# A transformer layer with experts: the second queue of expert blocks runs down from expert 7, fewer weights are cast through DRAM, and the end of attention is written out by hand

## The diff under test

- The two bfloat16 weight copies in DRAM hold experts 1 to 6 only: 96 casts in place of 112, seven after each of thirteen residuals and five after the fourteenth.
- Odd slots take the sorted blocks from the last one down, so that they begin at expert 7. The weights of expert 7 are cast straight into SBUF, half of its first matrix before the end of attention, the rest after the gather of the first rows. Slots past the number of blocks get no rows and no weight change.
- The pipeline's last three iterations (15 to 17) are written out by hand in an order of their own on every engine. Chunk 15's residual uses the buffer `xln`, which is loaded as soon as chunk 15 has been normalized for attention. The weights of expert 0 are issued in iteration 14, ahead of the scatter of chunk 12, and the last modulation weights and half of expert 7's first matrix ahead of the scatter of chunk 13.
- The gate's spread into `gbc` moves from before slot 0 into slot 0, and uses another PSUM bank; `hT2a` moves from the space of `xln` to that of `xres`, and waits for the stores of `y`.
- Pieces of the loop become functions (`residual`, `scatter_rows`, `scores`, `route`, `rank`, and on VectorE `add_out`, `top2`, `normalize2` and others) with the instructions that stood there.

```diff
-NPRE = 56
+NPRE = 48
...
-    w1b_d = nc.dram_tensor("w1b", [7168, 2048], BF16).ap()
-    w2b_d = nc.dram_tensor("w2b", [7168, 2048], BF16).ap()
+    w1b_d = nc.dram_tensor("w1b", [6144, 2048], BF16).ap()
+    w2b_d = nc.dram_tensor("w2b", [6144, 2048], BF16).ap()
...
-        hT2 = [at("hT2a", 2048, BF16, o_xln)[0], at("hT2b", 2048, BF16, o_ez)[0]]
+        hT2 = [at("hT2a", 2048, BF16, o_xres)[0], at("hT2b", 2048, BF16, o_ez)[0]]
...
+                sp.wait_ge(v_xn, NCH)
+                sp.dma_start(out=xln, in_=x_d[15 * 128:16 * 128, :]).then_inc(d_xl, 16)
+                sp.wait_ge(p_x1, 30)
+                sp.dma_start(out=y_d[14 * 128:15 * 128, :], in_=xres).then_inc(d_yst, 16)
+                sp.wait_ge(p_x1, 32)
+                sp.dma_start(out=y_d[15 * 128:16 * 128, :], in_=xln).then_inc(d_yst, 16)
...
+                def first_w1(q, js=range(4)):
+                    for j in js:
+                        r0 = 7168 * q + j * 256
+                        g.dma_start(out=w1q[q][:, j * 4096:(j + 1) * 4096].rearrange("p (c n) -> p c n", c=2),
+                                    in_=w1_d[r0:r0 + 256, :].rearrange("(p c) n -> p c n", c=2)).then_inc(d_w1f[q][j], 16)
+
+                def first_w2(q):
+                    for j in range(4):
+                        r0 = 7168 * q + j * 256
+                        g.dma_start(out=w2q[q][:, j * 4096:(j + 1) * 4096].rearrange("p (c n) -> p c n", c=2),
+                                    in_=w2_d[r0:r0 + 256, :].rearrange("(p c) n -> p c n", c=2)).then_inc(d_w2f[q][j], 16)
...
-                for i in range(1, 18):
+                def residual(c, hf):
+                    xr = xres if c < 15 else xln
+                    g.wait_ge(v_m, 2 * c + hf + 1)
+                    g.tensor_tensor(out=xr[:, hf * 512:(hf + 1) * 512],
+                                    in0=xr[:, hf * 512:(hf + 1) * 512], in1=tmp,
+                                    op=ALU.add).then_inc(p_x1, 1)
+
+                def scatter_rows(c):
+                    g.wait_ge(v_idx, c + 1)
+                    for t in range(2):
+                        k = 2 * (c % 2) + t
+                        g.indirect_dma_start(
+                            out=rows_d, out_offset=bass.IndirectOffsetOnAxis(posi[:, k:k + 1], 0),
+                            in_=row[c % 2].bitcast(I32), in_offset=None).then_inc(d_sc[c % 2], 16)
+
+                for i in range(1, 15):
                     O, Rr = i - 1, i - 2
-                    if i == 15:
+                    g.wait_ge(d_xr, 16 * (O + 1))
+                    residual(O, 0)
+                    residual(O, 1)
+                    precast((i - 1) * 7, min(i * 7, 2 * NPRE))
+                    if i == 14:
                         g.wait_ge(t_k, 32)
-                        for j in range(4):
-                            g.dma_start(out=w1q[0][:, j * 4096:(j + 1) * 4096].rearrange("p (c n) -> p c n", c=2),
-                                        in_=w1_d[j * 256:(j + 1) * 256, :].rearrange("(p c) n -> p c n", c=2)).then_inc(d_w1f[j], 16)
+                        first_w1(0)
                         g.wait_ge(t_v, 64)
-                        for j in range(4):
-                            g.dma_start(out=w2q[0][:, j * 4096:(j + 1) * 4096].rearrange("p (c n) -> p c n", c=2),
-                                        in_=w2_d[j * 256:(j + 1) * 256, :].rearrange("(p c) n -> p c n", c=2)).then_inc(d_w2f[j], 16)
-                    if has(O):
-                        g.wait_ge(d_xr, 16 * (O + 1))
-                        for hf in range(2):
-                            g.wait_ge(v_m, 2 * O + hf + 1)
-                            g.tensor_tensor(out=xres[:, hf * 512:(hf + 1) * 512],
-                                            in0=xres[:, hf * 512:(hf + 1) * 512], in1=tmp,
-                                            op=ALU.add).then_inc(p_x1, 1)
-                    if i <= 14:
-                        precast((i - 1) * 8, i * 8)
+                        first_w2(0)
                     if has(Rr):
-                        g.wait_ge(v_idx, Rr + 1)
-                        for t in range(2):
-                            g.indirect_dma_start(
-                                out=rows_d, out_offset=bass.IndirectOffsetOnAxis(posi[:, 2 * (Rr % 2) + t:2 * (Rr % 2) + t + 1], 0),
-                                in_=row[Rr % 2].bitcast(I32), in_offset=None).then_inc(d_sc[Rr % 2], 16)
-                    if i == 15:
-                        g.wait_ge(a_Sb, 8 * 15)
-                        for k in range(8):
-                            g.dma_start(out=mst3[k],
-                                        in_=wmod_d[k * 128:(k + 1) * 128, 5120:6144]).then_inc(d_m3, 16)
+                        scatter_rows(Rr)
+                g.wait_ge(a_Sb, 8 * 15)
+                for k in range(8):
+                    g.dma_start(out=mst3[k],
+                                in_=wmod_d[k * 128:(k + 1) * 128, 5120:6144]).then_inc(d_m3, 16)
+                g.wait_ge(t_g, 64)
+                first_w1(1, range(2))
+                g.wait_ge(d_xr, 16 * 15)
+                residual(14, 0)
+                residual(14, 1)
+                g.wait_ge(d_xl, 16)
+                residual(15, 0)
+                scatter_rows(13)
+                residual(15, 1)
+                scatter_rows(14)
+                scatter_rows(15)
 
...
-                weights_end = g.to_reg(3583)
+                weights_end = g.to_reg(3071)
...
-                g.wait_ge(t_g, 64)
-                for j in range(4):
-                    gather_w1(1, j)
+                first_w1(1, range(2, 4))
                 g.wait_ge(t_out, 32)
-                for j in range(4):
-                    gather_w2(1, j)
+                first_w2(1)
...
+                pe.wait_ge(v_qeT, 16)
+                pe.wait_ge(v_kdT, 16)
+                pe.wait_ge(a_g, 64)
+                scores()
+                pe.wait_ge(v_ogT, 30)
+                pe.wait_ge(v_lg, 14)
+                out_half(0, R[0])
+                head(15, 0)
+                head(15, 1)
+                pe.wait_ge(v_m, 29)
+                out_half(1, R[0])
+                head(15, 2)
+                head(15, 3)
+                pe.wait_ge(v_rk, 13)
+                rank(13)
+                pe.wait_ge(v_og, 62)
+                transposes(T, sg, 8).then_inc(t_Tog, 1)
+                pe.wait_ge(v_og, 64)
+                pe.wait_ge(v_ogT, 31)
+                transposes(T, sg, 8, 8).then_inc(t_Tog, 1)
+                pe.wait_ge(v_ogT, 32)
+                pe.wait_ge(v_m, 30)
+                out_half(0, R[0])
+                pe.wait_ge(v_U, 8 * (NCH - 1))
+                out_half(1, SB)
+                pe.wait_ge(v_xn2, 15)
+                transposes(T, row[0], 8).then_inc(t_Th, 1)
+                pe.matmul(SA[:, 0:8], identb, zcols[:, 0:8], start=True, stop=False)
+                pe.wait_ge(d_m3, 128)
+                for k in range(8):
+                    for cc in range(8):
+                        mm = pe.matmul(SA[:, cc:cc + 1], mst3[k][:, cc * 128:(cc + 1) * 128],
+                                       siluc[:, k:k + 1], start=False, stop=(k == 7 and cc == 7))
+                mm.then_inc(t_m3, 1)
+                pe.wait_ge(v_h2T, 15)
+                pe.wait_ge(v_am, 16)
+                route(R[2])
+                pe.wait_ge(v_rk, 14)
+                rank(14)
+                pe.wait_ge(v_xn2, 16)
+                transposes(T, row[1], 8).then_inc(t_Th, 1)
+                pe.wait_ge(v_h2T, 16)
+                pe.wait_ge(v_m, 31)
+                route(R[0])
+                pe.wait_ge(v_rk, 15)
+                rank(15)
...
+                def spread_gb(hf):
                     if hf > 0:
                         pe.wait_ge(v_gbc, 3)
                     pe.wait_ge(v_dgb, hf + 1)
-                    pe.matmul(SB, onesf, tmp, start=True, stop=True).then_inc(t_gb, 1)
+                    pe.matmul(OB[0], onesf, tmp, start=True, stop=True).then_inc(t_gb, 1)
...
+                def normalize2(c):
+                    ve.wait_ge(a_r2, c + 1)
+                    if c > 1:
+                        ve.wait_ge(d_sc[c % 2], 32 * (c // 2))
+                        ve.wait_ge(t_Th, c - 1)
+                    ve.tensor_scalar(out=row[c % 2][:, 0:1024], in0=xres if c < 15 else xln,
+                                     scalar1=mv2[:, 0:1], scalar2=rs2, op0=ALU.subtract,
+                                     op1=ALU.mult).then_inc(v_xn2, 1)
...
+                mask_scores(15)
+                add_out(14, 0, R[0])
+                top2(13)
+                gated(15, 0)
+                gated(15, 1)
+                add_out(14, 1, R[0])
+                gated(15, 2)
+                gated(15, 3)
+                ve.wait_ge(t_out, 30)
+                evict_og(15, 0)
+                evict_og(15, 1)
+                stats2(14)
+                normalize2(14)
+                add_out(15, 0, R[0])
+                row_gates(13)
```

(187 more changed lines are left out.)

143 lines of the change are left out of this document (35 added, 108 removed).

## The computation

```python
x = x + ga * attn(layernorm(x) * (1 + ca) + sa)        # sa, ca, ga, sb, cb, gb from silu(c) @ wmod
x = x + gb * ffn(layernorm(x) * (1 + cb) + sb)         # ga, gb kept at least 0.25 in size

def attn(h):                     # gated linear attention, 4 heads, per-channel decay g <= 0
    q, k, v = h @ Wq.T, h @ Wk.T, h @ Wv.T
    g = log_sigmoid(h @ Wgk1.T @ Wgk2.T + bgk2) / 32
    # S_t = diag(exp(g_t)) S_{t-1} + k_t v_t^T ;  o_t = q_t^T S_t / sqrt(256)
    o = rms_normalize(o) * rms_w
    return (o * silu(h @ Wg.T)) @ Wout.T

def ffn(h):                      # 8 experts, each token goes to its top 2
    gate = top-2 of softmax(h @ router_w.T), scaled to sum 1
    return sum over e of gate[:, e] * (gelu(h @ w1[:, e]) @ w2[e])     # 1024 -> 2048 -> 1024
```

## Where the time went without the edit

| | us |
|---|---|
| median of 3 runs | 1668.42 (1655.87 to 1693.8) |
| the profiled execution | 1657.67 |
| its span on the slowest core, number 3 | 1656.1 |
| span of the other cores | 1634.0 to 1640.8 |

### One profiled run, no edit

The page is one execution under the profiler, slowest core; times in us unless marked ns, Lnnn a source line. Parts: engine busy times, 40 slices in busy tenths (PEclk is TensorE's granted clock), DMA queues, the critical chain, the costliest instruction groups (busy, mean ns, idle before and its releaser), DMA issues.

```text
span 1656.1 us, 25713 instructions; the slowest of 8 cores (1634.0 to 1656.1 us)
## 1 busy us (share of the span) xinstructions
PE 1343.4 (81%) x8907; PEld 778.0 (47%) x8907; DVE 636.4 (38%) x1731; ACT 455.2 (27%) x891; POOL 460.9 (28%) x516
## 2 busy tenths in 40 slices
PE   1338598889888989888772179999999999999995
PEld 1114243444343444334331056667676666767663
DVE  0103356565655566556542332322223223232320
ACT  1114254444453445435430011111111111111110
POOL 4000101222221011222222144445444444534411
PEclk9968798999998999889886579999999999999998
DMA  9998699999998999999899672828288292317213
GB/s 175 173 181 133 103 127 125 136 128 150 138 138 128 128 130 137 145 130 138 126 132 185 124 235 43 263 39 268 38 245 275 40 268 39 53 27 250 57 27 51
DMA packets 59261, 224.76 MB, mean 136 GB/s; under 512 B 25181, under 2 KB 25565, under 8 KB 49152
## 3 DMA queue, kind: packets, MB, share of 16 engines
q0 software_dynamic: 51360, 196.46, 67.5%
q1 hardware_dynamic: 7776, 26.65, 6.3%
HBM read 407.15 MB, written 100.73 MB: 307 GB/s over the span
## 4 chain that ended last, share of the span: by engine, by line
PE 48%; DMA 40%; another core or an unknown queue 3%; DVE 3%; POOL 3%; issue 2%; ACT 0%; DVEq 0%; POOLq 0%; SPq 0%; ACTq 0%
DMA xres<-x 22%; PE R L743 20%; DMA y<-xres 11%; PE O L762 10%; PE SA L762 5%; PE SB L762 5%; PE R L519 4%; DMA xrows<-row,posi 4%; DMA wo<-wmod 2%; POOL xres L380 2%; PE T L513 1%; DMA wo<-WoutT 1%; PE R L513 1%; PE R L526 1%
## 5 line engine op out<-in xcount | busy, mean ns | idle before, releaser
L885 ACT ACTIVATE heT<-R 128x512 bf16<-128x512 f32 x184 | 108.3, 597 | 584.3 <-PE R L743 582.0
L743 PE MATMUL R<-hT2a,wqk 128*128 128x256 bf16 x1536 | 172.2, 275 | 9.3 <-issue 9.3
L519 PE MATMUL R<-wqk,hT 128*128 128x512 bf16 x512 | 143.0, 437 | 32.2 <-DMA wqk<-WqkT 17.4
L743 PEld LDWEIGHTS R<-hT2a,wqk 128*128 128x128 bf16 x1536 | 151.5, 99 | 30.5 <-issue 9.5
L388 POOL DMA_INDIRECT xrows<-row,posi x32 | 32.4, 1014 | 477.5 <-DVE posi L1121 473.1
L743 PE MATMUL R<-hT2b,wg 128*128 128x256 bf16 x1408 | 155.5, 273 | 0.0
L743 PEld LDWEIGHTS R<-hT2b,wg 128*128 128x128 bf16 x1408 | 137.8, 98 | 18.3
L519 PE MATMUL R<-wg,hT 128*128 128x512 bf16 x512 | 119.5, 382 | 18.2 <-DMA wg<-WgT 18.2
L519 PE MATMUL R<-wv,hT 128*128 128x512 bf16 x512 | 120.3, 384 | 15.6 <-DMA wv<-WvT 15.6
L526 PE MATMUL R<-wo,ogT 128*128 128x512 bf16 x512 | 119.5, 388 | 13.1 <-DMA wo<-WoutT 9.8
L762 PE MATMUL O<-wv,heT 128*128 128x512 bf16 x384 | 114.2, 379 | 0.0
(11 more groups left out here) (208 smaller groups left out, 2097.0 us busy)
## 6 DMA issues: line engine op xcount, KB each, us to landing
w1b<-w1t POOLq DMA_DIRECT2D x56, 512.0 KB
w2b<-w2t POOLq DMA_DIRECT2D x56, 512.0 KB
xln<-x SPq DMA_DIRECT2D x16, 512.0 KB, 20.9
xres<-x SPq DMA_DIRECT2D x16, 512.0 KB
y<-xres SPq DMA_DIRECT2D x16, 512.0 KB, 13.1
wo<-wmod POOLq DMA_DIRECT2D x8, 768.0 KB, 85.0
wo<-wmod POOLq DMA_DIRECT2D x8, 512.0 KB, 23.4
wqk<-WqkT POOLq DMA_DIRECT2D x8, 512.0 KB, 45.7
```

The source lines that it names most:

```text
L519: mm = pe.matmul(bank, hT[:, k * 128:(k + 1) * 128], w[:, k * 2048 + off:k * 2048 + off + 512], start=(k == 0), stop=(k == 7))
L743: mm = pe.matmul(R[fp % 2][:, u * 256:(u + 1) * 256], w1q[q][:, w0:w0 + 128], hT2[q][:, k * 256:(k + 1) * 256], start=(k == 0), stop=(k == 7))
L885: act.activation(out=heT[:, fp * 512:(fp + 1) * 512], in_=R[fp % 2], func=AF.Gelu).then_inc(a_he, 1)
```

## Measured

The edit saved 3.0% of the run time.

The changed kernel takes 1626.84 us in the median of four runs (1610.37 to 1640.5), the kernel before 1667.22 us beside it. The ratio is 0.9697, with a 95% interval of 0.9597 to 0.9796: faster. The profiled execution took 1610.37 us, its slowest core (number 4) 1608.7 us. In some executions of most kernels here a few cores run some per cent longer (here those of 1640.5 and 1638.05 us); the ratios, the times that are given one by one, and the rows of the last experiment (its cores 4 to 7) are free of this.

A forecast was written before the change was run, and what follows sets the result against it. Up to about 860 us the kernel was taken as held by residual stores and reloads amid DMA engines filled by casts. 1657.7 - 43 (loop) - 2 (tail) = 1613 us profiled; 1617 us for the median, range 1590 to 1650.

The forecast's parts named there:

- The loop, up to the residual of chunk 13: Attention loop: one cast of eight fewer in thirteen intervals, taken as 3.3 us each, 43 us gained.
- TensorE's own pace: Attention loop: TensorE's need and waits that do not all vanish cut the gain per interval from 4.0 to 3.3 us.
- the estimate from the queue's share: Cast queue: 81.4% of 260 us for 26.24 MB, so one 0.5 MB cast costs about 4.0 us of all engines.
- TensorE's need: Attention loop: TensorE needs about 40.4 of the 46 us between residuals.
- The tail, from there to the first expert matmul: After chunk 13's residual: two gains of 12 us against 22 to 32 us, counted as zero to a few us gained.
- the modulation and the gate's spread: Tail: both leave the path to the first expert matmul, some 12 us gained.
- three casts fewer: Tail: fewer casts ahead of the path to the first expert matmul give another 12 us.
- the 4 MB: Tail: modulation and half of expert 7's first matrix now stand before chunk 13's scatter, costing 22 to 32 us.
- The slots, from there to the end: Expert slots: they remain 23, bound by TensorE, so no change.
- The feared loss: Last two normalizations run one after the other behind 12 MB, loop at TensorE's pace, ending at 1705 us; slower: chance 0.10.

The follow-up runs named there:

- the last experiment: The changed kernel with the first half of expert 7's first matrix (2 MB) issued after the gathers of the first rows: 1614.58 us median of five, ratio 0.9673.

## Review

### Why the prediction was right, and where its terms were off

The main cause of the gain is the number of weight casts that share the DMA engines with the attention loop: seven after each chunk in place of eight. With the eighth cast put back into the changed kernel, and nothing else, single executions took 1657.62 and 1667.73 us, where the kernel before took 1645.63 to 1667.44 us on that chip. With the seven casts put into the kernel before, and nothing else (expert 7's weights are then not loaded), it was 1594.27 to 1596.98 us, and the loop was as short as in the changed kernel (756.3 and 757.7 us to the residual of chunk 13, in the median of cores; 807.5 us before). The two runs bracket the matter from both sides: the loop's 50 us belong to the casts, and the hand-written end of attention and the reversed queue of expert blocks bring none of it; with eight casts they leave the kernel no faster than it was.

The forecast was 1613 us for a profiled execution and 1617 us for the median; they took 1610.37 and 1626.84 us. That the first came so close is in part luck: the loop gave 7 us more than forecast, and the tail nearly 5 us less.

**The loop, up to the residual of chunk 13 (predicted 43 us, measured 50.3).** The mechanism was forecast: the chain ran through the store of the residual tile and the next load into the same buffer, and both were slow while the DMA engines were 98% busy. The Trainium skill, page "DMA: Bandwidth & Descriptors", section "Queues, rings and completion order", says that each DMA engine takes turns among the queues that have work for it, a packet at a time. The trace doesn't show the packets; what it shows is that a load of 0.5 MB on SyncE's own queue took 28.16 us while the casts on GpSimd's queue held 81.4% of the DMA engines.

The term was too small by one step: 3.3 us an interval were taken in place of 4.0, for fear of TensorE's own pace. Measured on the slowest cores, the interval went from 47.1 us (200.7 to 813.6 us, thirteen intervals) to 43.2 us, 3.9 us less for one cast, close to the estimate from the queue's share (81.4% of 260 us for 26.24 MB, 4.0 us per 0.5 MB). As TensorE sets the pace at the end, 3.9 us may be less than what a cast costs the DMA engines. The interval before was also read too short, 46 us, because the last of the fifteen is only 31 us (858.35 to 889.69 us); that doesn't enter the 43 us.

The fear had a reason, but the limit lies just below. TensorE's need was read from its busy time, 40.4 us an interval; the pace at which it holds the loop is 42.8 us. With six casts in place of seven, the DMA engines went from 91 to 79% in 400 to 600 us and the residual of chunk 13 moved by 0.9 us over thirteen intervals. So at seven casts the loop has gone over from the DMA engines to TensorE, and taking away one more cast was worth next to nothing. The waits of TensorE from 200 to 800 us show the change of hands. Before (engine, line, waited for: us in total, times, longest us):

```profile
PE SA L507 <- DVE U L932: 50.1, 17, 6.4
PE R L519 <- ACT kd L835: 13.1, 13, 1.6
```

After:

```profile
PE R L571 <- ACT kd L921: 20.2, 14, 1.6
PE SA L540 <- DVE U L1024: 17.0, 22, 3.0
```

The long waits for VectorE's state update `U` (50.1 us, up to 6.4 us each) stood behind the late residual. VectorE's multiply for the residual, which waits for GpSimd's add to free `tmp`, comes in the program ahead of the update; what VectorE waited there, before and after:

```profile
DVE tmp L988 <- POOL xres L380: 86.6, 12, 9.9
```

```profile
DVE tmp L1058 <- POOL xres L392: 28.8, 6, 6.5
```

With the loads in time 17.0 us of TensorE's wait for the update are left, and none is longer than 3.0 us. The short waits for ScalarE's exponentials (13.1 and 20.2 us, none above 1.6 us) stay.

**The tail, from there to the first expert matmul (predicted 2 us gained, measured 2.7 us lost).** The sum had 12 us for the modulation and the gate's spread, which leave this path, and 12 us for three casts fewer, against 22 to 32 us for the 4 MB that now stand ahead of the scatter of chunk 13. That makes 2 us gained to 8 us lost; the forecast took the best end of it. The mis-sized term is that of the casts: three fewer ahead of the first weights gave 7.5 us, measured in the kernel before with nothing but the fewer casts, not 12. The price of the bytes lay at the low end: taking 2 of the 4 MB out of the way made this stage 10.9 us shorter, 5.4 us per MB where 5.6 to 8.1 were taken. If the other 2 MB, which no run moved, cost as much (about 22 us in all, an estimate), the measured loss of 2.3 us in the median of cores leaves about 12 us for the modulation and the spread, as forecast; but no run tried that term, and the next point shows that part of it comes back.

**The slots, from there to the end (predicted no change; 0.2 us longer on the slowest cores, 8.6 us in the median of cores).** The spread of the gate was not removed but moved, from before slot 0 to the middle of it. There the second half of the slot writes to a PSUM bank (memory for matrix results) that the spread uses, and VectorE, which has to copy the spread out, first evicts the rows of slot 1. So TensorE waits: from the first expert matmul to the first one of the second matrix it was 17.6 us before (967.36 to 984.98 us), and 25.7 us after (919.78 to 945.47 us). Of these 8.1 us more, 5.0 us are TensorE's wait for the second copy, 0.8 us a wait for the spread's input, and some 2 us the spread's own products. In the median of cores this stretch went from 17.3 to 25.4 us, and all that follows it from 663.1 to 663.5 us: the slots' whole loss lies here. It follows the new order and not the casts: the kernel before with only the fewer casts has 17.5 us for this stretch, the changed kernel with eight casts 24.7 us. On the slowest cores the slots as a whole don't show it, because core 3 of the kernel before took 688.7 us for them when the median was 680.6 us. No run put the spread alone back in its old place.

**The feared loss.** The way to slower was that the last two normalizations would run one after the other behind 12 MB, so that the time would end at 1705 us. They do run so: in the chain of waits the scatter of chunk 12 is waited for 36.43 us and that of chunk 13 another 23.21 us, 59.6 us together. But nearly the same was paid before, where the chain has two waits as well: 44.47 us for the scatter of chunk 13, and ahead of it, for that of chunk 12,

```profile
851.32 14.20 DMA xrows<-row,posi
```

That makes 58.7 us. What moved from one scatter to the other came out nearly even, and so the outcome didn't turn.

### What to carry to other kernels

Where DMA engines are nearly full and a tile must be stored and reloaded each turn, count what every background transfer costs the engines per turn, and take away transfers until the chain changes hands; here taking away the eighth cast of a turn did that, and taking away the seventh brought next to nothing. What stands ahead of a transfer in GpSimd's DMA queue delays it: put small transfers on the critical path ahead of bulk that is needed later, here worth 5.4 us per MB. Moving a wait out of one stage is a gain only when the place to which it goes has slack for it.

### What the runs showed of the hardware

Between six, seven and eight casts per turn the loop is not a smooth curve but a corner: 42.8, 42.8 and 47.2 us per interval in the median of cores of the changed kernel, with the DMA engines 79, 91 and 95% busy in 400 to 600 us. The granted clock of TensorE in that stretch was 0.92 of a full 2.4 GHz with eight casts, when it was busy 168.42 of 200 us, and 0.97 with six, when it was busy 183.08 us.

In the tail of the changed kernel TensorE is busy 5.90 us of the 60 us from 860 to 920 us, and its granted clock there is 0.50, the lower of its two levels (1.2 GHz); over the first 40 us of the slots it is 0.84:

```profile
core 4: us, PE busy (x) PEld busy (x) DVE busy (x) ACT busy (x) POOL busy (x), PEclk, DMA share, GB/s
860.00:920.00 60.00, 5.90 (x110) 5.16 (x111) 25.53 (x124) 2.08 (x5) 16.67 (x19) 0.50 0.55 118
920.00:960.00 40.00, 34.17 (x206) 21.36 (x205) 8.68 (x36) 4.78 (x8) 6.99 (x7) 0.84 0.85 154
```
